# Five shared PSUM banks: a limit per kind of product in the planner, and the order planned anew

### Which function is being tuned?

```python
# layer 0, 16 heads of 16
x = layernorm(tgt, n1_g, n1_b)
q, k, v = split(x @ qkv_w.T)                       # self attention: 1024 x 1024 scores per head, causal
scores = where(allowed_pos, q @ k.T / sqrt(256), NEG); scores = where(causal, -inf, scores)
tgt = tgt + softmax(scores) @ v @ sa_out_w.T + sa_out_b
x = layernorm(tgt, n2_g, n2_b)
tgt = tgt + cross_attention(x, memory)             # 1024 x 77 scores per head
x = layernorm(tgt, n3_g, n3_b)
x = tgt + relu(x @ ff_w1.T + ff_b1) @ ff_w2.T + ff_b2
# layer 1, 16 heads of 64
out = cross_attention(x, ctx) @ Wo + bo + x        # 1024 x 77 scores per head, mask added
return layernorm(out, ln_g, ln_b)
```

### What was edited?

The planner gets a table AT_MOST. A product of the kinds named in it may take a new bank among the five only while fewer than two of them are held by, or were last used by, products that the same kind of operation drains; with two, it must take one of these two when it comes free. The model's duration for SEL (the causal selection on GpSimd) is another formula, and eleven of the planner's numbers have new values. The functions that emit instructions are the same: order on the engines and bank numbers come out anew.

```diff
                 if units[0][0][4]:
-                    blocks = sum(len(pieces) for pieces in units)
-                    op("pool", "SEL", b, w, s, 0.2 + 0.15 * blocks, *[...])
+                    op("pool", "SEL", b, w, s, (0.12 + 0.11 * len(units)) * len(units[0]), *[...])
...
-PERIOD, FIRST, STRETCH, EAGER = 381.8092, 66.9176, 2.0, 0.0015
-SELF_HALF, SELF_FIRST, SELF_STEP, MAX_AHEAD = 30.4166, 273.9245, 26.5733, 60.0
-CTX_FIRST, CTX_STEP, CTX_LATE = -1.1993, 26.6827, 11.6763
-PRE_NORM, PRE_SPLIT, PRE_HALF, FF_PLACE = 160.0, 163.3992, 24.2761, 1.0
+PERIOD, FIRST, STRETCH, EAGER = 381.8092, 66.9176, 2.4973, 0.0005
+SELF_HALF, SELF_FIRST, SELF_STEP, MAX_AHEAD = 29.6639, 273.9245, 26.5733, 57.6154
+AT_MOST = {"MAX": 2, "SC0": 2, "SC1": 2, "FF1": 2, "QKV": 2}
+CTX_FIRST, CTX_STEP, CTX_LATE = -1.4691, 26.6827, 9.2148
+PRE_NORM, PRE_SPLIT, PRE_HALF, FF_PLACE = 123.9225, 163.3992, 26.2978, 1.0
...
+    def allowed(name, r):
+
+        mine = [x for x, user in held[r].items() if user and user[1] == drain(("pe", name, 0, 0, 0))[1]]
+        return mine if len(mine) >= AT_MOST.get(name, 99) else list(held[r])
...
-                for x, user in held[r].items():
+                for x in allowed(name, r):
+                    user = held[r][x]
...
-                c = min(held[r], key=lambda z: when(held[r][z]))
+                c = min(allowed(k[1], r), key=lambda z: when(held[r][z]))
```

More of the change, by code:

```diff
@@ L247, in program_ops @@
                 if units[0][0][4]:
-                    blocks = sum(len(pieces) for pieces in units)
-                    op("pool", "SEL", b, w, s, 0.2 + 0.15 * blocks, *[("act", "S", b, w, 4 * s + u) for u in range(len(units))])
+                    op("pool", "SEL", b, w, s, (0.12 + 0.11 * len(units)) * len(units[0]), *[("act", "S", b, w, 4 * s + u) for u in range(len(units))])
             op("act", "EVO", b, w, 0, 0.55, ("pe", "VAL", b, w, len(SLOTS[hf]) - 1), ("pe", "OT", *before, 0), ("dve", "NLN1", b, 7, 0))
```

### What did one profiled run look like?

One profiled execution on the slowest core, in us unless ns is written; L12 is line 12 of the kernel. 1 busy time (PEld: TensorE's weight loads), 2 busy tenths in 40 slices (PEclk: granted clock), 3 DMA queues, 4 the chain that ended last, 5 costly groups with the idle time before them and its releaser, 6 DMA issues. The chain is left out here.

```text
span 1610.4 us, 26584 instructions
## 1 busy us (share of the span) xinstructions
PE 1549.6 (96%) x9434; PEld 1065.4 (66%) x9434; DVE 912.3 (57%) x1981; ACT 919.1 (57%) x2568; POOL 499.9 (31%) x803
## 2 busy tenths in 40 slices
PE   7889999999999999999999999999999999999996
PEld 5546655676776556676775567676665666787884
DVE  4477666266666764266758763357757663336322
ACT  2445557666555666656556556656465566656432
POOL 1403323252233123351332223342332223344222
PEclk8789999999999999999999999999999999999998
DMA  7551120003200101104100100214000000110000
GB/s 235 181 160 58 74 86 24 1 30 104 62 18 4 38 1 40 50 27 122 46 18 1 38 4 5 79 50 123 26 4 32 21 4 4 39 54 4 4 8 10
DMA packets 51956, 76.15 MB, mean 47 GB/s; under 512 B 8571, under 2 KB 45552, under 8 KB 49904
## 3 DMA queue, kind: packets, MB, share of 16 engines
q1 hardware_dynamic: 49632, 72.48, 14.2%
q10 hardware_dynamic: 2192, 1.97, 0.4%
HBM read 30.96 MB, written 17.98 MB: 30 GB/s over the span
## 5 line engine op out<-in xcount | busy, mean ns | idle before, releaser
L1411 DVE TENSOR_REDUCE mxp<-bank 128x1 f32<-128x512 f32 (+3 forms) x608 | 360.1, 652 | 49.8 <-PE bank L1096 27.5
L1272 ACT ACTIVATE U<-bank 128x512 f32<-128x512 f32 x576 | 324.4, 607 | 106.4 <-PE bank L1112 95.8
L1310 ACT ACTIVATE prob<-bank,neg 128x77 f32<-128x77 f32 x1024 | 246.7, 356 | 110.1 <-DVE neg L1439 109.8
L1033 POOL TENSOR_TENSOR prob<-prob,rec 128x616 f32<-128x616 f32 x128 | 156.9, 1227 | 308.8 <-DVE rec L1449 308.1
L1094 PE MATMUL bank<-KS,QS 97*128 97x512 bf16 (+3 forms) x768 | 207.8, 333 | 7.0 <-DVE mxp L1411 4.1
L1439 DVE TENSOR_REDUCE neg<-bank 128x4 f32<-128x308 f32 x256 | 118.1, 471 | 152.1 <-PE bank L1051 148.9
L1112 PE MATMUL bank<-QS,KS 99*128 99x512 bf16 (+3 forms) x768 | 198.2, 329 | 3.8 <-ACT U L1272 1.8
L1376 DVE TENSOR_TENSOR cur<-bank,cur 128x256 f32<-128x256 f32 x128 | 54.0, 422 | 220.1 <-PE bank L1051 219.7
L1007 POOL TENSOR_SCALAR_AFFINE_SELECT U<-U 128x512 f32<-128x512 f32 (+1 forms) x160 | 83.6, 544 | 248.8 <-ACT U L1272 248.7
L1127 PE MATMUL bank<-U,V 128*17 128x512 f32 (+3 forms) x1536 | 154.4, 490 | 4.3 <-POOL U L1007 4.1
L1051 PE MATMUL bank<-A,small 128*128 128x308 f32 x512 | 153.6, 427 | 0.0
(11 more groups left out here) (159 smaller groups left out, 2317.4 us busy)
## 6 DMA issues: line engine op xcount, KB each, us to landing
QS<-U SPq DMA_DIRECT2D x96, 128.0 KB, 2.4
KS<-U SPq DMA_DIRECT2D x96, 128.0 KB, 2.4
out_y<-cur SPq DMA_DIRECT2D x32, 128.0 KB, 1.7
scr_VW<-VW SPq DMA_DIRECT2D x3, 1280.0 KB, 4.5
VW<-scr_VW SPq DMA_DIRECT2D x3, 1280.0 KB, 5.4
scr_A<-A SPq DMA_DIRECT2D x6, 616.0 KB, 4.3
A<-scr_A SPq DMA_DIRECT2D x3, 1232.0 KB
U<-in_x SPq DMA_DIRECT2D x24, 128.0 KB, 2.2
```

The lines of the kernel that those rows point to most:

```text
L1033: pool.tensor_tensor(x, x, rec16[:, k, i * half:(i + 1) * half].unsqueeze(2).broadcast_to([P, half, M]), ALU.mult).then_inc(signal, 1)
L1272: act.activation(probs[:, k % 2, i % 4, :], have(act, name, b, t, i)[:], ACT.Exp).then_inc(signal, 1)
L1310: last = act.activation(prob[k][:, h * M:(h + 1) * M], o[:, r * M:(r + 1) * M], ACT.Exp, bias=neg16[:, k, h:h + 1])
L1411: dve.reduce_max(mxp[:, t % 2, part, hd:hd + per, y], o[:, 0:per * w].rearrange("p (h n) -> p h n", h=per), AX.X).then_inc(signal, 1)
```

### How fast was the old version?

| | before |
|---|---|
| time, median of 3 (us) | 1614.21 (1610.67 to 1617.28) |
| profiled execution, its own time (us) | 1612.19 |
| span in the profile (us) | 1610.4 |
| TensorE matmul (PE) busy (us) | 1549.6 |
| TensorE weight load (PEld) busy (us) | 1065.4 |
| VectorE (DVE) busy (us) | 912.3 |
| ScalarE (ACT) busy (us) | 919.1 |
| GpSimd (POOL) busy (us) | 499.9 |
| instructions | 26584 |

### What was expected?

The prediction took TensorE to bound the kernel and summed 1614 - 16 (MAX) - 3 (transposes) + 5 (SC) = 1600 us, between 1575 and 1622, with chance 0.56 for faster by over 0.5%.

### Did it help?

Run time stayed within half a per cent, down by 0.37%.

The changed kernel takes 1607.9 us (1602.5 to 1616.4, 20 runs) against 1613.9 us (1609.3 to 1620.8, 20 runs): ratio 0.9963, 95% interval 0.9949 to 0.9977. It is 6 us faster, inside the forecast range; 14 us were forecast.

What follows compares the result with a forecast made beforehand.

Steps and rivals of the forecast that it cites:

- TensorE bounds the kernel, and only waits can shrink: From 450 to 830 us TensorE is busy 373.85 of 380 us; no instruction changes, so only its waits can shrink.
- 16 us from MAX's waits: MAX weight loads waited 49.0 us for the reduction on VectorE; about a third, 16 us, was expected back.
- S stays as it is: The 63.5 us that S waits behind its exponent stay, since S has banks of its own.
- 3 us from transposes: Transposes behind the GpSimd product, 8.4 us of TensorE idle, may give back 3 us by better placing.
- 5 us lost to the limit on SC: SC with two banks must wait a whole exponent turn; without filler from the planner, some 5 us return.
- The way to the other side: Cap of two on SC, FF1 and QKV turns five-bank runs into waits on drains: 1627 us; slower by over 0.5%: 0.19.

### Why the forecast missed: the order of other products has a price

The forecast named TensorE as the bound and expected 14 us: 16 back from MAX products (self attention scores) that wait for their reduction on VectorE, 3 from transposes, 5 lost to limits on the context scores SC. The kernel won 6.

**The main cause.** The change wins what was expected of it, and more, but its limits also cut up the KA products (context weights times context, 64 rows by 77 columns, only in the first 240 us). Before, KA stood on TensorE in a few runs of 24 to 64 matmul records; with the limits, the planner puts single KA products of eight records between MAX products. Their 256 records took 42.3 us of TensorE instead of 22.8; with the limits alone they took 36.7, with the new numbers alone 24.0. Over the program, gaps (the time from one matmul's start to the next one's, less the time in which its columns stream) plus the cost of half clock fell by 21.5 us after 440 us and rose by 17.6 between 60 and 240 us. In that stretch KA and the small row products of its source line cost 20.7 us more, and everything else 3.1 less. With the same limits and one more rule, the eight KA products of a batch in a row, the kernel took 1578.4 us against 1612.6 before, 2.3% faster; KA was back to 24.2 us. That is some 30 us below the changed kernel, more than the 20.7: about 18 us came back on KA's line, and 7.6 on other products of the same stretch, which ran less at half clock. With the limits switched on only after KA was planned it took 1592.4.

- **TensorE bounds the kernel, and only waits can shrink.** The first half is right: PE was 97% busy after. The second is the step that failed: with the instructions unchanged, the forecast put the price of a new order among other products at nothing, and it was 20.7 us on KA's line. The same instructions in another order took other times: eight KA records by themselves 1.05 us, in a run 0.51, as neighbours use opposite halves of the rows; at half clock alone 1.92. PE busy time rose by 7.8 us while the kernel became faster. The Trainium skill, Perfetto Trace Analysis, § Identifying the Most-Contended Engine, calls matmul busy time a poor measure of the distance to the peak, as matmuls are pipelined; here it pointed the wrong way.
- **16 us from MAX's waits.** Right in kind and near in size: weight loads of MAX waited 36.3 us for the reduction instead of 49.0, 12.7 less. The gaps between two bf16 products of different kinds (mostly MAX, its mask part and S, the scores whose exponent ScalarE takes) fell from 31.5 to 11.9 us. The new order changes more often from an f32 product to a bf16 one (625 times instead of 476), and those gaps rose from 44.8 to 53.6.
- **S stays as it is.** Wrong: its weight loads waited 41.9 us instead of 63.5. Groups of S with nothing but MAX between them were 129 before and 39 after, and the median time from one group to the next went from 1.25 to 1.53 us. That S has its own banks did not keep the order around it from changing.
- **3 us from transposes.** Too much for the wait that was named, too little for the whole: TensorE's idle time behind the GpSimd product went from 8.4 to 7.4 us, all its idle time before the transposes from 11.2 to 8.1, and the gaps before them from 21.4 to 14.6.
- **5 us lost to the limit on SC.** The loss is there: the gaps before the context scores rose from 8.4 to 18.5 us, 10.1 in all. What the forecast left out is that the limits win more elsewhere: with KA in runs, taking the limits from the context scores, from FF1 and QKV (the first feed-forward product and the projection), and leaving MAX's, gave 6.6 us back at the context scores and yet cost 24.8 us in all (1603.2 against 1578.4), 11.0 of it before the transposes. Which of the four limits carries that was not tried.
- **The way to the other side** was a loss in runs of SC, FF1 and QKV. Most of the loss came in KA, which has no limit of its own: limits on some kinds decide what stands between them.

**Limits and numbers.** Neither part was faster by itself: the limits alone took 1617.5 us and the new numbers (with the new duration for SEL) alone 1621.3, against 1612.6 before. Limits with old numbers and KA in runs took 1598.6, 18.9 us less than without the runs: cut-up KA had eaten the limits' gain. The new numbers added 20.2 us to that (1578.4). KA in runs without any limit was not tried, so how much of this the rule would win by itself is open.

**What stays open.** In the changed kernel the clock was at half from 112 to 135, 187 to 193 and 228 to 238 us, and each fall came during a single KA product between MAX products. Half clock cost 8.0 us more than before in the stretch from 60 to 240 us; in all 20 executions the mean granted clock was 0.973 to 0.981, against 0.979 to 0.988 in the 32 executions of the kernel before that the experiments were timed against. But the kernel before was also at half from 107 to 118 us, with no KA product for 25 us ahead of it. And with the limits alone KA was cut up too, yet the clock fell only from 179 to 189 us. So cutting up KA shows its price in both runs that did it, but what tips the clock is not settled.

### What carries over to other kernels?

When a planner or a limit reorders work on the engine that bounds the kernel, don't price only the waits it removes: look for products whose cost depends on their neighbours, above all small ones that use half the rows, and keep those in runs. Compare stretch by stretch, by the gaps between products rather than by busy share: 21.5 us won and 17.6 lost looked like 6 us of nothing much. Test the parts of a change together as well as alone, as here neither part was faster by itself.

### What did the runs show of the hardware?

- Two neighbouring products of eight 64-row, 77-column f32 records, in opposite halves of the rows, ran over each other with no order from the program but that they were neighbours: 0.51 us a product against 1.05 alone. The first record of the second started at 153.861 us, before the last three of the first (153.967 on).
- A group of such records (KA) before a bf16 product held TensorE for 0.20 us from its last record's start to the next product's (median, full clock; 0.35 at half), against 0.065 between records in a run: each cut has a price of its own.
- The granted clock fell to half, and stayed there, while TensorE was 100% busy in the records: from 180 us to the fall at 187, and from 220 us to the fall at 228, it had no idle time either (before the fall at 112 it had been idle for 0.4 us at 109.4). The rows of the changed kernel in those stretches, and of the kernel before, at half from 107 to 118 us without KA and at full clock from 120 us on with KA in runs; columns PE busy, clock, DMA share, GB/s:

```profile
111.00:136.00 25.00, 25.00 (x112) 0.52 0.31 110
187.00:194.00 7.00, 7.00 (x42) 0.54 0.22 90
228.00:239.00 11.00, 11.00 (x65) 0.55 0.00 0
```

```profile
100.00:120.00 20.00, 17.02 (x94) 0.74 0.45 122
120.00:240.00 120.00, 118.64 (x962) 1.00 0.17 68
```
